# A fused recommender head: loads of the first tile in four parts, warm-up without a wait, two reloads moved, and eight stages for W1's second loading

**Profile.** How to read it: one execution, slowest core, us unless ns; L and a number is a source line. 1 busy time by engine, 2 the same in 40 slices (tenths; PEclk the granted TensorE clock), 3 DMA queues, 4 the chain that set the end, 5 groups by cost and what they waited for, 6 DMA issues and landing times.

```text
span 495.6 us, 7282 instructions
## 1 busy us (share of the span) xinstructions
PE 482.6 (97%) x2328; PEld 404.0 (82%) x2328; DVE 349.7 (71%) x589; ACT 167.7 (34%) x291; POOL 153.8 (31%) x121
## 2 busy tenths in 40 slices
PE   6988999999999999999999999999999999999996
PEld 6988988788888888888888888888888888888883
DVE  3988699579967996689978935742685574642576
ACT  4542453224222411253324222422433372342321
POOL 3960199874444444477980000000000000000000
PEclk9999999999999999999999999999999999999999
DMA  8999424960191019622890094069004000000000
GB/s 230 328 218 217 118 84 127 247 136 1 37 266 39 0 39 245 144 81 69 190 246 6 2 253 87 0 129 209 0 19 151 16 1 1 0 0 0 1 1 2
DMA packets 30643, 48.81 MB, mean 98 GB/s; under 512 B 2928, under 2 KB 9108, under 8 KB 30616
## 3 DMA queue, kind: packets, MB, share of 16 engines
q1 hardware_dynamic: 17816, 27.50, 21.2%
q10 hardware_dynamic: 12800, 20.97, 18.2%
HBM read 48.46 MB, written 0.01 MB: 98 GB/s over the span
## 4 chain that ended last, share of the span: by engine, by line
PE 86%; DVE 5%; DMA 4%; issue 2%; SPq 1%; ACT 1%; POOL 1%; ACTq 0%; DVEq 0%
PE ps L478 27%; PE ps L480 27%; PE ps L479 26%; DMA h<-in_L_rec_W_dram 4%; PE ps L504 3%; PE ps L505 3%; DVE h L627 2%; DVE x_hl L642 1%; ACT x_hl L355 1%; DVE sum_in L841 1%; SPq L221 1%; SPq L247 1%; POOL w_hl L314 0%; DVE xT L627 0%; ACTq L228 0%
## 5 line engine op out<-in xcount | busy, mean ns | idle before, releaser
L478 PE MATMUL ps<-x_hl,w_hl 128*128 128x512 f32 (+1 forms) x576 | 211.7, 368 | 3.5 <-ACT x_hl L355 1.9
L480 PE MATMUL ps<-x_hl,w_hl 128*128 128x512 f32 (+1 forms) x576 | 211.3, 367 | 0.0
L479 PE MATMUL ps<-x_hl,w_hl 128*128 128x512 f32 (+1 forms) x576 | 210.5, 365 | 0.0
L478 PEld LDWEIGHTS ps<-x_hl,w_hl 128*128 128x128 f32 x576 | 108.6, 189 | 21.9 <-ACT x_hl L355 3.9
L480 PEld LDWEIGHTS ps<-x_hl,w_hl 128*128 128x128 f32 x576 | 108.6, 189 | 18.4
L479 PEld LDWEIGHTS ps<-x_hl,w_hl 128*128 128x128 f32 x576 | 108.7, 189 | 18.1
L355 ACT CAST x_hl<-xT 128x512 fp32r<-128x512 f32 (+1 forms) x96 | 55.9, 585 | 154.8 <-PE ps L480 84.2
L642 DVE TENSOR_TENSOR x_hl<-xT,x_hl 128x512 fp32r<-128x512 f32 (+1 forms) x96 | 68.0, 711 | 49.1 <-ACT x_hl L355 48.1
L314 POOL TENSOR_TENSOR w_hl<-h,w_hl 128x512 fp32r<-128x512 f32 x48 | 69.6, 1460 | 37.3 <-ACT w_hl L349 35.1
L642 DVE TENSOR_TENSOR x_hl<-h,x_hl 128x512 fp32r<-128x512 f32 (+1 forms) x48 | 41.6, 869 | 30.6 <-ACT x_hl L355 29.3
L631 DVE STREAM_TRANSPOSE xT<-x_raw 128x512 f32<-128x512 f32 x80 | 52.8, 690 | 7.7 <-DMA x_raw<-in_r_x_dram 7.6
(11 more groups left out here) (91 smaller groups left out, 343.0 us busy)
## 6 DMA issues: line engine op xcount, KB each, us to landing
x_raw<-in_r_x_dram ACTq DMA_DIRECT2D x16, 1024.0 KB, 15.8
h<-in_L_rec_W_dram SPq DMA_DIRECT2D x48, 256.0 KB, 8.5
x_raw<-in_r_x_dram SPq DMA_DIRECT2D x8, 1024.0 KB, 9.9
x_raw<-in_r_x_dram ACTq DMA_DIRECT2D x4, 512.0 KB, 7.8
x_raw<-in_r_x_dram SPq DMA_DIRECT2D x4, 512.0 KB, 8.1
x_raw<-in_L_rec_W_dram SPq DMA_DIRECT2D x1, 2048.0 KB, 9.0
x_raw<-in_r_x_dram ACTq DMA_DIRECT2D x8, 128.0 KB, 6.9
x_raw<-in_r_x_dram SPq DMA_DIRECT2D x8, 128.0 KB, 8.7
```

The lines of the kernel that those rows point to most:

```text
L478: pe.matmul(acc, w_hi_ap, x_hi_ap, start=start, stop=False)
L479: pe.matmul(acc, w_hi_ap, x_lo_ap, start=False, stop=False)
L480: return pe.matmul(acc, w_lo_ap, x_hi_ap, start=False, stop=stop)
```

**Timings so far.**

- median of 3 runs: 498.72 us (497.9 to 498.97)
- the profiled execution: 497.35 us, its span 495.6 us
- PE busy: 482.6 us (97%)
- DVE busy: 349.7 us (71%)
- ACT busy: 167.7 us (34%)
- GpSimd busy: 153.8 us (31%)
- granted PE clock: 0.998 of full speed
- chain that ended last: PE 86%, DVE 5%, DMA 4%

**Computes.**

```python
def reference(x, W1, b1, g1, beta1, W2, b2, g2, beta2, W3, b3, Wc, bc):
    # x (2048, 32, 64); W1 (2048, 1024); W2 (1024, 512); W3 (512, 64); Wc (64 + 496, 1)
    def batchnorm(h, g, beta):              # over the batch
        return g * (h - mean(h, 0)) * rsqrt(var(h, 0) + 1e-5) + beta
    gram = einsum('bnd,bmd->bnm', x, x)
    pairs = gram[:, IU, JU]                 # upper triangle, 496 pairs
    flat = x.reshape(2048, 2048)
    h = batchnorm(relu(flat @ W1 + b1), g1, beta1)
    h = batchnorm(relu(h @ W2 + b2), g2, beta2)
    hof = h @ W3 + b3
    return concatenate([hof, pairs], 1) @ Wc + bc
```

**Modification.** Tile 0 comes in four parts of four steps k instead of three of 4, 4 and 8. SyncE issues the sixteen loads of W1 in order, with its quarters of an x part behind k = 0, 4, 8 and 12; ACT issues its quarters of parts 1, 2 and 3 at its casts k = 0, 3 and 7, and those of the second half of tile 0 at k = 10 to 13. PE's warm-up no longer waits for the first load of W1. ACT's reload of `x_raw` for tile 1 stands behind all casts of the first half (it stood behind k = 13), and the second behind k = 8 (it stood behind k = 5). DVE turns two steps of the second half inside the first loop instead of four behind it. Of the 31 small loads of Wc, 11 are issued behind the first stages of W1. The second loading of W1 has 8 stages instead of 4.

```diff
--- before.py
+++ after.py
@@ -57,10 +57,10 @@
 V_END = V_B + TILES
 LAG = HL_SLOTS
 WARM_UP = 22
-HALF1_AT = 3 * KT // 4
+WC_EARLY = 20
 C_AT = KT - 6
-X_PART2_AT = 6
-PARTS = ((0, 4), (4, 8), (8, KT))
+X_HALF1_AT = 10
+PARTS = tuple((k, k + 4) for k in range(0, KT, 4))
 PART_OF = [i for i, (lo, hi) in enumerate(PARTS) for _ in range(lo, hi)]
 TURNED_EARLY = KT // 2
 QUAD = P // TILES
@@ -194,6 +194,7 @@
         w1_v = W1.rearrange("(i t e) n -> t i e n", t=KT, e=DK)
         VE = [K2 // 2, K2 // 2]
         W_FROM = (0, 2, V_B)
+        W_STAGES = (KT, 2 * W_STAGE, W_STAGE)
         AT_W2 = list(range(TURNED_EARLY + 1, KT, 2))
 
         def turned_slot(many, k):
@@ -204,7 +205,9 @@
 
         def w_stage(w, k):
 
-            return h1[:, k // TILES, k % TILES, :] if w == 0 else h1[:, K2 - w, k % W_STAGE, :]
+            if w == 0:
+                return h1[:, k // TILES, k % TILES, :]
+            return h1[:, K2 - 2 if w == 2 or k % W_STAGES[w] >= W_STAGE else K2 - 1, k % W_STAGE, :]
 
         def w1_rows(w, k):
 
@@ -240,21 +243,21 @@
         @block.sync
         def _(sp):
             def load_w1(w, k):
-                if w and k >= W_STAGE:
-
-                    sp.wait_ge(w_hi, w * KT + k - W_STAGE + 1)
-                    sp.wait_ge(w_lo, w * KT + k - W_STAGE + 1)
+                if w and k >= W_STAGES[w]:
+
+                    sp.wait_ge(w_hi, w * KT + k - W_STAGES[w] + 1)
+                    sp.wait_ge(w_lo, w * KT + k - W_STAGES[w] + 1)
                 sp.dma_start(w_stage(w, k), w1_rows(w, k)).then_inc(w_loaded[k], 16)
 
-            load_w1(0, 0)
-            load_part(sp, 0, 0, (0, 1))
-            load_w1(0, 1)
-            load_part(sp, 0, 1, (0, 1))
-            for k in range(2, X_PART2_AT):
+            def load_wc(i):
+                at = HO + i * (2 * NF - i - 1) // 2
+                src = Wc[at:at + NF - 1 - i, :].rearrange("a o -> o a").to_broadcast([DK, NF - 1 - i])
+                sp.dma_start(c_raw[DK * i:DK * i + DK, i + 1:NF], src).then_inc(c_loaded, 16)
+
+            for k in range(KT):
                 load_w1(0, k)
-            load_part(sp, 0, 2, (0, 1))
-            for k in range(X_PART2_AT, KT):
-                load_w1(0, k)
+                if k % 4 == 0:
+                    load_part(sp, 0, k // 4, (0, 1))
             for part in range(len(PARTS)):
                 load_part(sp, 1, part, (0, 1))
             for i, v in enumerate((b1, g1, beta1)):
@@ -265,19 +268,22 @@
                              v.rearrange("(m p) -> m p", p=P)).then_inc(par_loaded, 16)
 
             sp.wait_ge(pool_set, 1)
-            for i in range(NF - 1):
-                at = HO + i * (2 * NF - i - 1) // 2
-                src = Wc[at:at + NF - 1 - i, :].rearrange("a o -> o a").to_broadcast([DK, NF - 1 - i])
-                sp.dma_start(c_raw[DK * i:DK * i + DK, i + 1:NF], src).then_inc(c_loaded, 16)
+            for i in range(WC_EARLY):
+                load_wc(i)
             reload_x(sp, 1, 1, (0, 1), x_first, HALVES[0])
             for k in range(W_STAGE):
                 load_w1(1, k)
+            for i in range(WC_EARLY, NF - 1):
+                load_wc(i)
             reload_x(sp, 2, 1, (0, 1), x_loaded, HALVES[1])
+
+            sp.wait_ge(c_split, 2)
             for k in range(W_STAGE, KT):
                 load_w1(1, k)
             reload_x(sp, TILES, TILES - 1, (0, 1))
             reload_x(sp, V_B, 0, (0, 1))
-            sp.wait_ge(c_split, 2)
+            sp.wait_ge(w_hi, 2 * KT)
+            sp.wait_ge(w_lo, 2 * KT)
             for k in range(KT):
                 load_w1(2, k)
             with sp.Fori(2, TILES) as n:
@@ -337,7 +343,6 @@
         @block.scalar
         def _(act):
             load_part(act, 0, 0, (2, 3))
-            load_part(act, 0, 1, (2, 3))
 
             act.wait_ge(pool_set, 2)
             act.copy(warm[:, :], ones[:, 0:1])
@@ -409,16 +414,15 @@
 
             for k in range(KT):
                 hi_of_w1(0, k)
-                if k == 1:
-                    load_part(act, 0, 2, (2, 3))
-                if X_PART2_AT <= k < X_PART2_AT + len(PARTS):
-                    load_part(act, 1, k - X_PART2_AT, (2, 3))
+                if k in (0, 3, 7):
+                    load_part(act, 0, 1 + k // 3, (2, 3))
+                if X_HALF1_AT <= k < X_HALF1_AT + len(PARTS):
+                    load_part(act, 1, k - X_HALF1_AT, (2, 3))
                 hi_of_x(0, k, True, slice(0, HB), first=True)
-                if k == HALF1_AT + 1:
-                    reload_x(act, 1, 1, (2, 3), x_first, HALVES[0])
+            reload_x(act, 1, 1, (2, 3), x_first, HALVES[0])
             for k in range(KT):
                 hi_of_x(1, k, True, slice(HB, NT))
-                if k == HL_SLOTS + 1:
+                if k == KT // 2:
                     reload_x(act, 2, 1, (2, 3), x_loaded, HALVES[1])
                 if k == KT - 2:
                     act.wait_ge(c_built, 2)
@@ -511,7 +515,6 @@
 
 
             pe.wait_ge(pool_set, 2)
-            pe.wait_ge(w_loaded[0], 16)
             for _ in range(WARM_UP):
                 pe.matmul(ps[7][:, 0:P], ones[:, :], ones[:, :], start=True, stop=True)
             tile1(0, cols=slice(0, HB), weights=0, reuse_banks=False)
@@ -673,14 +676,14 @@
                     lo_of_x(0, k, True, slice(0, HB), True)
                     if k + 2 < KT:
                         turn(0, k + 2, True, 0, False)
-                for k in range(HL_SLOTS):
-                    turn(1, k, True, 1, False)
+                    else:
+                        turn(1, k + 2 - KT, True, 1, False)
 
             def second_half():
 
                 for k in range(KT):
                     lo_of_x(1, k, True, slice(HB, NT), False)
-                    for kk in (HL_SLOTS + 2 * k, HL_SLOTS + 2 * k + 1):
+                    for kk in (2 * k + 2, 2 * k + 3):
                         if kk < KT:
                             turn(1, kk, True, 1, False)
                     if k >= KT - 3:
```

**Effect.** New time over old: 1.0038, so close to no change.

The changed kernel took 501.24 us (median of 9 runs, 499.0 to 502.81) beside 499.4 us of the kernel before (9 runs, 497.9 to 500.93): a ratio of 1.0038, 95% interval 1.0021 to 1.0054. It is slower by 1.8 us, where 494.4 us were forecast.

What follows compares the result with a forecast made beforehand. The prediction took PE, busy for 482.6 of 495.6 us, to set the end. It summed 1.8 (start) + 3.5 (stalls) - 1 (tight loads) = 4.3 us, so 498.7 - 4.3 = 494.4 us, range 491.5 to 497.2.

Steps and rivals of the forecast that it cites:

- nothing else in the diff can win anything: Whole diff: only PE's waits in the first 60 us, 4.6 us at the start and about 3.5 later, offer gains.
- What is won here should reach the end unchanged: From the first 60 us to the end: PE never waits long until the tail, so the 4.3 us gain stays.
- now arrives close to its use: Reload of x for the next tile: tight arrival, charged 1 us together with tile 0's parts 2 and 3 barely in time.
- The terms for tile 0: Tile 0: 1.8 us from the start plus 3.5 from stalls, less 1 for tight loads, 4.3 us gained.
- the start: PE's warm-up, no longer waiting for the first load: about 3 us offered, 1.8 counted because x's second part lands later.
- the removed stalls: PE waits of 1.9 and 1.6 us in tile 0 go, as ACT's reloads of x stand behind the casts: 3.5 us.

**Why the prediction was wrong.**

The forecast was 494.4 us, 4.3 us of gain; measured were 501.24 us beside 499.4, a loss of 1.8. Of these 6.1 us between forecast and result, 2.7 came from late loads of Wc, which turned the change into a loss. The other 3.4 were missing without them as well, because the reload of x for tile 1 came no earlier.

**Cause of the loss: the late loads of Wc.** The change moves 11 loads of Wc, each at most 0.2 KB, behind 1 MB of a reload of x and 1 MB of W1 in SyncE's queue. They were issued by 41.3 us and landed at 56.6; DVE stood 10.3 us for them, PE 6.9 us behind DVE, and then ran at half clock until about 63.5 us, some 2.6 us more. The prediction put this move at nothing, without a reason. It said that "nothing else in the diff can win anything" and looked only for gains there; the order of small loads can lose. With these loads issued early again and all else as changed, the ratio to the kernel before went from 1.0038 to 0.9984, 2.7 us back. With the same loads issued as late, but by ACT's queue, they were there at 48.9 us and the ratio was 0.9978. So it is their place in the queue, and neither their issue time nor the full DMA engines alone. The Trainium skill, page "DMA: Bandwidth & Descriptors", section "Queues, rings and completion order", says that an engine takes a queue's descriptors in ring order and goes round between the queues that have work; by that a small load behind megabytes waits for them in its own queue and not in another one, and the two landings, 56.6 and 48.9 us, agree.

**"What is won here should reach the end unchanged" failed.** This is the second error, the larger one, and it holds without the late loads too. With all loads of Wc early, tile 0's second half starts at 35.46 us instead of 37.66, and tile 1 still at 62.8 us as before (62.46). The step to tile 1 hangs on the reload of x: it was there at 56.49 us (before: 55.89). From that landing to the first product of tile 1 it took 6.30 us there, and between 6.30 and 6.42 us in the five other kernels with the loads of Wc on time or nearly so. In the kernel before it was 6.57 us, with PE never waiting: its PE and its DMA ended within a few tenths of one another. So PE's waits of the kernel before, 3.5 us in tile 0, were slack against a load that came no earlier. The prediction had noticed that this reload "now arrives close to its use" but priced it at a share of 1 us; it took the whole gain, 3.5 us of waits.

Why did the landing not follow the issue, which moved from 45.7 to 43.5 us? What is shown is that the load is bound, at least in part, by what runs beside it: with W1's 1 MB put behind it, it landed at 55.30 us, tile 1 started at 61.60 and the ratio fell to 0.9939, the largest gain measured. The traces add that both kernels had to move the same 13.7 MB by 60 us. By 30 us the kernel before had moved 8.39 MB of them and the changed one with Wc early 7.88, and its DMA engines had less idle time to catch up in (their share was 1.18, 0.84, 1.03 and 1.06 in the four stretches of 5 us from 30 us on; in the kernel before 0.73, 1.07, 1.05 and 0.71). With tile 0's x in three parts, 2,176 packets fewer, 8.05 MB had been moved by 30 us and the reload landed at 56.70, so the smaller parts are not the cause. In that kernel SyncE's first reload was also issued at 32.9 us instead of 37.8, so the 31 loads of Wc in front of it do not explain the landing either.

**The terms for tile 0 came out right in sum, in one execution.** The prediction counted 1.8 us for the start, 3.5 for the removed stalls and 1 off: 4.3. In the profiled executions the second half of tile 0 started 2.9 us earlier (34.75 for 37.66), and the wait of 1.2 us inside it was gone: 4.1 us in hand at step 11 of the second half, before the stall. That is near 4.3 partly by luck: three other kernels, which up to there differ from the changed one in the small loads of Wc at most, started the second half at 35.25, 35.46 and 35.96 us, 0.5 to 1.2 us later. The stalls were sized rightly. Putting the reload back in front of ACT's last casts brought back a PE wait of 1.58 us.

**The step to the start was misread.** The 1.8 us were put down to the warm-up that no longer waits. With all loads of Wc early, putting the wait back made the first product 2.5 us later and the second half start no later (34.40 us beside 35.46); the time was the same as far as the runs tell (0.9987 of the kernel before, beside 0.9984). The free warm-up shows no gain: what it offers is given back in gaps, 146 products of PE from 10 to 30 us against 177 with the wait. How much the new order of the loads gained was not tried alone.

**What stays open:** the waits and the clock account for the 5.4 us of the profiled execution, the slowest of nine; what the faster ones lost, by median 1.8 us, is not split up here. Their granted clock over the whole execution was 0.990 to 0.995 (the profiled one 0.989, the kernel before 0.998 in its profiled one), so by these figures they too had stretches at the lower level, which no profile shows. The eight stages for W1 were not tried alone, nor the parts with everything else as before, nor ACT's later issue of its loads for the second half of tile 0 (21 to 28 us instead of 17 to 20), which may be why fewer bytes had been moved by 30 us.

**What to carry to other kernels.**

When loads change places in a queue, price the ones that move back, however small: what counts is the megabytes in front of them and the engine that waits for them in program order. A wait of the busiest engine is worth its length only if the next input comes earlier too: find the next load that it needs, and see from the trace whether its landing moves with its issue. Put bulk that is needed later behind the load that is needed first.

**What the runs showed of the hardware.**

- Loads of at most 0.2 KB issued by about 41 us landed after 15 us in SyncE's queue, behind 2 MB issued from 33 us on, and after 7 us in ACT's queue, behind 1 MB issued at 30.6 us, with the same 16 DMA engines full in both (busy share 1.06 to 1.08).
- A load of 2 MB issued 2.3 us earlier landed 0.6 us later (issued at 43.5 instead of 45.7 us, there at 56.5 instead of 55.9). Issued at 44.0 us with 1 MB of other loads behind instead of ahead of it, it was there at 55.3.
- PE's clock fell after short waits, in one profiled execution each: after 2.6 us without work (the late loads of Wc in ACT's queue) the granted clock was 0.77 from 55 to 60 us and 0.55 from 60 to 65; after 2.8 us (warm-up waiting again) and after 2.0 us (x in three parts) it was 0.92 and 0.74 in both; after 1.7 us (all loads of Wc early) it stayed at 1.00. So the length of the wait alone did not set what it cost. The Trainium skill, page "TensorE: Matmul & The Clock Gate", has in its section "What's actually happening" the same two levels, 1.2 and 2.4 GHz; the rows of 0.50 and 1.00 agree.
